# VectorE's low dequantisation product moved ahead of the next tile's reciprocal

### What does this kernel compute?

```python
def fp4_quant_dequant(x):                       # blocks of 16 along the last axis
    scale = max(max(abs(xb)) / 6.0, 1e-12)      # per block
    idx = searchsorted(_MID, abs(xb / scale))
    return _GRID[idx] * sign(xb) * scale
def _L0_ffn_ref(x, w_gate, w_up, w_down):       # 256 -> 704 -> 256
    gate, y = fp4_linear(x, w_gate), fp4_linear(x, w_up)
    h = silu(gate) * y
    return fp4_linear(h, w_down)
x = x + 0.5 * _L0_ffn_ref(_layernorm(x), ...)
x = x + _L0_attn_ref(_layernorm(x), ...)
x = x + 0.5 * _L0_ffn_ref(_layernorm(x), ...)
```

### Which lines change?

In each VectorE slot the low product of the FFN tile moves up: it now stands right behind the high product, so ahead of the softmax reciprocal (L1049), `f_sl` (L1053), the next tile's reciprocal (L1060), the attention addition (L1068) and the block maximum (L1073). No instruction is added or taken away, and no other engine's program changes.

```diff
                     v.tensor_tensor(pairs(h_dq[:, n % 2, 0:FF]), pairs(h_q[:, n % 2, :]),
                                     per_pair(h_sh[:, n % 2, :, :], FB), ALU.mult).then_inc(dh_done.sem, 1)
+                    dve.wait_ge(sl_done.sem, sl_done.at(n + 1, pair))
+                    v.tensor_tensor(pairs(h_dq[:, n % 2, FF:2 * FF]), pairs(h_q[:, n % 2, :]),
+                                    per_pair(h_sl[:, n % 2, :, :], FB), ALU.mult).then_inc(dl_done.sem, 1)
                 if s.query[4] is not None:
...
                     v.tensor_reduce(f_am[:, :], blocks(f_xn[:, :], XB), AX.X, ALU.max,
                                     apply_absolute_value=True).then_inc(f_am_done.sem, 1)
-                if s.tile[3] is not None:
-                    n = s.tile[3]
-                    dve.wait_ge(sl_done.sem, sl_done.at(n + 1, pair))
-                    v.tensor_tensor(pairs(h_dq[:, n % 2, FF:2 * FF]), pairs(h_q[:, n % 2, :]),
-                                    per_pair(h_sl[:, n % 2, :, :], FB), ALU.mult).then_inc(dl_done.sem, 1)
                 if s.front[2] is not None:
```

### What did one profiled run look like?

One profiled execution on the slowest core, in us unless ns is written; L12 is line 12 of the kernel. 1 busy time (PEld: TensorE's weight loads), 2 busy tenths in 40 slices (PEclk: granted clock), 3 DMA queues, 4 the chain that ended last, 5 costly groups with the idle time before them and its releaser, 6 DMA issues.

```text
span 2372.8 us, 45698 instructions
## 1 busy us (share of the span) xinstructions
PE 2049.9 (86%) x12746; PEld 1184.7 (50%) x12746; DVE 2135.3 (90%) x3961; ACT 1752.3 (74%) x4475; POOL 831.4 (35%) x759
## 2 busy tenths in 40 slices
PE   2578998989899898989989899998999988899976
PEld 1244555555555455555555555555555545555543
DVE  5668999999899999989999999998989989999965
ACT  2477887877788787778778777877777877787752
POOL 3233333343233334324334333433433333343321
PEclk6799999999999999999999999999999999999987
DMA  1234444455454445445445444454545444454532
GB/s 55 52 74 80 97 88 99 94 98 102 91 97 87 100 92 99 96 90 99 91 90 100 93 96 96 86 104 83 105 89 98 95 87 98 88 103 97 90 68 61
DMA packets 741595, 214.23 MB, mean 90 GB/s; under 512 B 706464, under 2 KB 741152, under 8 KB 741408
## 3 DMA queue, kind: packets, MB, share of 16 engines
q1 hardware_dynamic: 741408, 212.54, 45.2%
HBM read 19.53 MB, written 16.78 MB: 15 GB/s over the span
## 4 chain that ended last, share of the span: by engine, by line
issue 60%; POOL 15%; DVE 10%; ACT 10%; PE 3%; DMA 1%; POOLq 1%; DVEq 0%; ACTq 0%; SPq 0%
POOL tile_area L612 6%; POOL x_later L618 3%; POOL f_rstd L589 2%; POOL a_rstd L564 1%; ACT a_xs L755 1%; DVE tile_area L1009 1%; ACT xs_hi L793 1%; ACT a_xs L774 1%; PE out_ps L1259 1%; PE gu_ps L1205 1%; DVE f_t L1018 1%; DVE tile_area L1111 1%; ACT L908 1%; ACT L762 1%; ACT f_xn L785 1%
## 5 line engine op out<-in xcount | busy, mean ns | idle before, releaser
L1205 PE MATMUL gu_ps<-wgu_hi,xT 128*128 128x512 f16 (+1 forms) x3072 | 929.4, 364 | 87.1 <-ACT tile_area L908 41.6
L612 POOL TENSOR_TENSOR tile_area<-tile_area,h_rs 128x704 f32<-128x704 f32 x256 | 381.9, 1492 | 1229.9 <-DVE h_rs L1060 1229.9
L1205 PE MATMUL gu_ps<-wgu_lo,xT 128*128 128x512 f16 (+1 forms) x1536 | 559.2, 364 | 0.0
L1205 PEld LDWEIGHTS gu_ps<-wgu_hi,xT 128*128 128x128 f16 x3072 | 302.5, 98 | 423.4 <-ACT tile_area L908 52.5
L1259 PE MATMUL out_ps<-wd_hi,hT 128*128 128x256 f16 x1536 | 370.2, 283 | 86.8 <-DMA hT<-h_dq 45.0
L1259 PE MATMUL out_ps<-wd_lo,hT 128*128 128x256 f16 (+1 forms) x1536 | 384.4, 284 | 0.0
L1111 DVE SCALAR_TENSOR_TENSOR tile_area<-gu_ps,gu_unit,tile_area 128x704 f32<-128x704 f32 x256 | 237.6, 928 | 53.9 <-PE gu_ps L1205 28.6
L717 ACT ACTIVATE h_y<-tile_area 128x704 bf16<-128x704 f32 x256 | 200.9, 785 | 79.5 <-POOL tile_area L612 78.1
L908 ACT ACTIVATE tile_area<-gu_ps,gu_unit 128x704 f32<-128x704 f32 x256 | 213.6, 834 | 50.8 <-PE gu_ps L1205 50.3
L1124 DVE TENSOR_REDUCE h_am<-tile_area 128x44 f32<-128x704 f32 x256 | 226.3, 884 | 6.7
L1009 DVE SCALAR_TENSOR_TENSOR tile_area<-h_y,tile_area 128x704 f32<-128x704 bf16 x256 | 226.7, 885 | 2.8 <-ACT h_y L717 2.5
(11 more groups left out here) (170 smaller groups left out, 4007.2 us busy)
## 6 DMA issues: line engine op xcount, KB each, us to landing
x<-in_L_attn_x SPq DMA_DIRECT2D x32, 512.0 KB, 4.0
out<-x_later SPq DMA_DIRECT2D x32, 512.0 KB, 3.6
hT<-h_dq SPq DMA_TRANSPOSE x256, 3.6
pT<-p SPq DMA_TRANSPOSE x128, 3.1
xT<-f_dq SPq DMA_TRANSPOSE x64, 4.3
w_raw<-in_L_ffn_w_down SPq DMA_DIRECT2D x1, 704.0 KB, 7.5
w_raw<-in_L_ffn_w_gate SPq DMA_DIRECT2D x1, 640.0 KB, 4.6
w_raw<-in_L_ffn_w_up SPq DMA_DIRECT2D x1, 640.0 KB, 5.7
```

Source lines behind the costliest of these rows:

```text
L612: g.tensor_tensor(blocks(h_xq[:, n % 2, :], FB), blocks(hid[:, n % 2, :], FB), per_block(h_rs[:, n % 2, 0:FB], FB), ALU.mult).then_inc(xq_ ...
L1205: ins = t_.matmul(dst, x, y, start=(i == 0), stop=(i == len(todo) - 1))
```

### What were the times without the change?

| what | us |
| --- | --- |
| time, median of 3 runs (lowest to highest) | 2367.03 (2366.31 to 2375.18) |
| span of the profiled execution | 2372.8 |
| VectorE (DVE) busy, share of the span | 2135.3 (90%) |
| TensorE (PE) busy | 2049.9 (86%) |
| ScalarE (ACT) busy | 1752.3 (74%) |
| GpSimd (POOL) busy | 831.4 (35%) |

### Did it help?

The edit cost 0.57% of the run time.

The changed kernel took 2384.06 us (2382.67 to 2386.29, 5 runs) beside 2370.66 us (5 runs) for the kernel before: a ratio of 1.0057, with a 95% interval of 1.0039 to 1.0076. It is slower by 0.6%, or 13 us. The profiled execution took 2385.6 us, with a span of 2383.8 us.

The account below looks back on a forecast made before the run. The prediction took VectorE, the busiest engine, to bound most slots. Its terms, 0.46 us lost and 0.46 us regained, summed to about zero for each of 32 sequences: 2366 us, range 2335 to 2388.

Parts of the forecast that it names:

- The held time goes: In slots 0 and 1, the low product is no longer held by GpSimd; up to 95 us of VectorE's busy time goes.
- Little of it lies on the path, because VectorE waits for the chain instead: VectorE, freed by 1.3 and 1.9 us, will wait in slots 1 and 2 for the GpSimd and ScalarE chain.
- The chain starts one product, 0.46 us, later: Slot 0's reciprocal, which releases GpSimd's division, now stands behind the low product, so the chain starts 0.46 us later.
- In slot 2 the 0.46 us come back: In slot 2 the product no longer follows the block maximum, so what stands behind that gains 0.46 us.
- way to a slower kernel: Delay stays, slot 2's division holds the small scale operation 0.3 us: 24 us, 2391 us; over 0.5% slower given 0.22.
- Elsewhere the order costs VectorE nothing: Outside the delay in slot 0 and its return in slot 2, the new order costs VectorE nothing.

### Why was the prediction wrong?

The change was forecast to make no difference: 2366 us, with a range up to 2388 us. It made the kernel 13 us slower. The main cause is the move in slot 0, at the head of a chain of other engines: with that one slot put back, the kernel took 2360.1 us, 24 us less than the whole change and 0.5% less than the kernel before (ratio 0.9929 to 0.9973). Of the time per sequence, 0.50 us came back in slots 0 and 1, where VectorE waits for that chain, and 0.40 us in slot 3, where TensorE's lower clock had cost it.

- *The held time goes.* Right. VectorE's low product, which GpSimd's operations had held in slots 0 and 1, fell from 213.3 to 134.6 us in all. The Trainium skill, in "SBUF — State Buffer", section "SBUF: two separate sides", says that a VectorE instruction with two inputs in SBUF and a GpSimd instruction that reads SBUF contend for a shared pair of ports under an exclusive lock, and that the one which starts first keeps it for the whole instruction. The traces agree: in one sequence of the kernel before, the two products, which read two tensors in SBUF, began 0.03 and 0.17 us behind a GpSimd operation and ended 0.37 and 0.38 us after it.
- *Little of it lies on the path, because VectorE waits for the chain instead.* Right, and shown: with slot 1 alone changed, the time did not move (ratio 0.9995), VectorE lost 49 us of busy time, and its wait for the SiLU grew by 50.6 us.
- *The chain starts one product, 0.46 us, later.* Right, and slightly too small. From slot 0's scale operation, as the mean of 28 sequences, the division began 0.44 us later, and the SiLU and `hid` of slot 1 0.50 us later. On the way 0.16 us came back, as GpSimd's first small operation was no longer stretched; in 9 of 28 sequences another 0.68 us were lost, where `a_shift` now fell behind a VectorE operation and was held.
- *In slot 2 the 0.46 us come back.* This step failed. Slot 2 became shorter by 0.07 us. The sum took the product out from behind the block maximum and forgot that it now stands ahead of it in the same slot. All that the move could win there was the 0.27 us that the maximum had waited for its input. And most of that went again: the small scale operation behind the maximum (`f_s`) was held by GpSimd's later division, 0.41 us in place of 0.19 us. The prediction had kept this hold only as a way to a slower kernel, at 0.3 us; it measured 0.22 us.
- *Elsewhere the order costs VectorE nothing.* This failed too, both ways. In slots 4 and 5 the sequence grew by 0.45 us: two subtractions waited for ScalarE's probabilities and began 0.28 us later in all, and a small operation behind the score maximum (`s_mneg`) was held beside GpSimd's division, 0.37 us in place of 0.22 us. With the change in these two slots alone the kernel took 2382.2 us beside 2372.35 us. In slot 2 the earlier product let SyncE issue the next load of `x` 1.8 us sooner, which took 44 us off ScalarE's wait for it. The score matmuls, which had run at TensorE's lower clock in 16 of 27 sequences, now ran at the full one in all, and slot 3 became 1.08 us shorter; alone this took the kernel to 2343.0 us, a ratio of 0.9868. Both lay largely outside VectorE's own order, in what waits for the operations that it moves.
- *What was not thought of:* TensorE's clock. The delay at the head of the chain let TensorE wait longer for the SiLU (1.87 us or more in 22 of 27 sequences, at most 1.70 us before), and its clock fell in the gate and up matmuls behind in 19 of the 27 (granted clock 0.61 in one such stretch). Slot 3 took 11.77 us in those and 11.17 us in the others. So slot 3 gained 0.64 us with the whole change, where it gained 1.04 us without the move in slot 0. Why the clock fell behind one wait and not behind another as long stays open.

The sum by sequence is then +0.59 (slots 0 and 1), -0.07 (slot 2), -0.64 (slot 3), +0.45 (slots 4 and 5) and -0.09 (slots 6 and 7): +0.23 us, or 7 us over 32 sequences; the other part of the 11 us between the two spans lies in the first and the last sequences, and wasn't traced to a cause. The parts don't add up from single runs: slots 0 and 1, slot 2, and slots 4 and 5 alone gave +0.33%, -1.32% and +0.40%, together -0.59%, while the whole change gave +0.57%. The move in slot 0 takes back a part of slot 2's gain, and what slot 3 gave back in the other two runs came mostly from the same slow score matmuls, which can go only once. Slots 3, 6 and 7 were not changed alone.

The prediction's way to a slower kernel, 2391 us for a delay that doesn't come back, was close in its time and named the right place, the head of the chain. Its nearness is in part luck: it lacked the loss in slots 4 and 5, the gain in slot 3 and the clock, which partly cancelled. By the same cancelling the measured time is only 18 us above the 2366 us forecast.

### What carries over to other kernels?

Where a wait follows a held operation by a fraction of a microsecond, the holding is worth nothing: ask first what ends that wait. When an operation moves in a fixed order, list everything that waits for it and for each operation that it passes, on every engine and on the DMA issuer; here the same move was worth -29 us in one slot alone and cost 24 us in another as part of the whole change, so it is best chosen slot by slot. Before a gain is put down to a wait that went, look at TensorE's granted clock with and without that wait: here nearly all of the large gain was the clock's.

### What did the runs show of the hardware?

- The holding goes both ways, down to small operations: GpSimd's `a_shift` on 128x4 took 0.88 us in place of 0.20 us beside a VectorE operation with two inputs in SBUF, and VectorE's `f_s` on 128x64 0.41 us in place of 0.19 us beside a GpSimd division. The block maximum L1076, with one input, took 1.16 us beside the same division, and was not held; nor was the division, at its usual 1.39 us.
- The low product took 518 ns (median, whole change) right behind the high product, and 461 ns (median, kernel before) in its old place, in most slots right behind the reciprocal.
- TensorE's granted clock fell behind waits, and not each time. With the whole change, of the waits for slot 1's SiLU in 27 sequences, it fell behind 11 of 14 of 1.87 to 1.89 us and behind all 8 of 2.62 to 2.85 us; in the kernel before, where this wait was 0.35 to 1.70 us, behind none. Ahead of the scores of the kernel before it fell behind 16 waits of 1.45 to 1.75 us and stayed at 1.00 behind 11 of 1.20 to 1.96 us. At the lower clock a matmul of 512 columns took 0.63 us in place of 0.38 us.
